# A message-passing layer on one core: destinations counted in groups of 14 tiles, and PE's five increments a batch joined into three

## The chip, the cores and the metric

The kernel runs on one core of a Trainium2 chip. The engines are named as in the profile: PE (TensorE, matmuls), PEld (its weight loads), DVE (VectorE), ACT (ScalarE), POOL (GpSimd) and SP (SyncE, which here only issues DMAs). The metric is the device time of one execution in microseconds (us); less is better.

## What is computed

There are N = 100000 nodes with 128 values each (`x`) and E = 50000 edges with a source, a destination and 64 values each (`edge_attr`). The edges come sorted by destination. The reference, cut to what matters:

```python
deg = jnp.maximum(jnp.zeros((n,)).at[dst].add(1.0), 1.0)
edge_weight = (deg[src] * deg[dst]) ** (-0.5)
edge_msg = relu(edge_attr @ W1e + b1e) @ W2e + b2e
messages = (x[src] + edge_msg) * edge_weight[:, None]
agg = segment_sum(messages, dst, num_segments=n)
combined = (1.0 + gin_eps) * x + agg
h = relu(combined @ W1n + b1n) @ W2n + b2n
out = h + x
out = out * rsqrt(mean(out * out, axis=-1) + RMS_EPS) * rms_w
return layernorm(x + out)
```

## The kernel before

Every engine has its own program, and semaphores order them. A producer's instruction increments a semaphore, and a consumer waits until it has reached a value. The edges are laid out as 128 partitions by T = 391 columns; a column of 128 edges is a tile, and TB = 4 tiles are a batch. CW = 392 is T filled up to whole batches, and there are 98 batches. The work has three stages.

**Counting.** The degree of every node is the number of edges that end in it. A node's number is split into a high part (its number over 128, HIGH = 782 values) and a low part (128 values). For each tile DVE writes a one-hot row of the high part for each edge into `oh_hi` (L818), ACT writes a row of signs for the low part into `steps` (L671), and PE multiplies the two and adds into two banks (L1108, L1109). `oh_hi` and `steps` have two buffers of 4 tiles each; PE increments `counted` after each group, and DVE and ACT wait for the group before the last (`need(dve, counted, b - 1)`). Behind it DVE copies the counts (`cnt`, L839, L840), turns them into digits, makes the lists of run lengths and destinations, and the edge stage begins.

**Edges.** Per batch, PE's `edge_step` runs in this order: a matmul that makes the hidden values of this batch (`bank<-eaT,w1e`, L1149), four transposes of the next batch's `edge_attr` (`turn_inputs`, L1140), 8 matmuls that look up the degrees of the sources of the first two tiles (`pick_counts`, half 0, L1131), the bias and the four matmuls that make the messages of the batch before (the mix, L1156, L1160), and 8 lookup matmuls for the other two tiles (half 1). Before, each of the five pieces ends in an increment of a semaphore of its own: `h_done`, `eaT_done`, `first_counted`, `m_done` and `second_counted`. ACT copies the transposed inputs (`eaT`, L685), makes `he` (L691), weighs the messages (`weights`, L698) and scales the finished sums (`scaled`, L713), for which it must wait until the scatter of four batches before has landed. DVE makes the one-hot rows for the lookups (`picks`, L843), reads the degrees out (`picked`, L925), adds `x[src]` to the messages (`msg`, L955) and adds up runs of one destination (`sums`, L945). POOL gathers `x[src]`, one indirect DMA per tile (L581), and scatters `scaled` into the aggregate in HBM, one indirect DMA per tile (L588). It issues 160 gathers ahead, waits until the aggregate has been filled with zeros (SP, L457), and then issues 390 scatters with the other 231 gathers beside the first 362 of them. The last run is added at the end (L609).

**Nodes.** The node stage then reads `x` and the aggregate in blocks and computes the rest of the reference.

The order on each engine is written out by hand; `run` unrolls a few steps, loops over the rest, and writes the last ones out again.

Of the kernel before, what the change touches and what calls it, by code (L numbers as in the profile page):

```python
# [47 lines left out]
def build(nc, x, src, dst, edge_attr, W1n, b1n, W2n, b2n, W1e, b1e, W2e, b2e, gin_eps, rms_w, out):  # L48
    f32 = mybir.dt.float32
    bf16 = mybir.dt.bfloat16  # L50
    f16 = mybir.dt.float16
    i32 = mybir.dt.int32
# [3 lines left out]
    P = 128  # L56
# [11 lines left out]
    BATCHES += BATCHES % 2  # L68
    CW = BATCHES * TB
    LAST_P = E - (P - 1) * T  # L70
    FIN_B, FIN_J = (T - 1) // TB, (T - 1) % TB
# [41 lines left out]
    with ExitStack() as ctx:  # L113
# [86 lines left out]
        hi_i = sb("hi_i", [P, T], i32)  # L200
        lo_i = sb("lo_i", [P, T], i32)
        src_hi_i = sb("src_hi_i", [P, CW], i32)
        src_lo_i = sb("src_lo_i", [P, CW], i32)
        oh_hi = sb("oh_hi", [P, 2, TB, HIGH], f16)
        steps = sb("steps", [P, 2, TB, P], f16)
        counting.close()
# [92 lines left out]
        picks_ready = sem("picks_ready")  # L299
        first_counted = sem("first_counted")  # L300
        second_counted = sem("second_counted")
# [4 lines left out]
        ds_ready = sem("ds_ready")  # L306
        eaT_done = sem("eaT_done")
        eaT_ready = sem("eaT_ready")
        h_done = sem("h_done")
        h_ready = sem("h_ready")  # L310
        m_done = sem("m_done")
        msg_ready = sem("msg_ready")
# [130 lines left out]
        def _(sp):  # L443
# [41 lines left out]
            def edge_loads(b):  # L485
                s, first, w, v = b % 2, b * EB * TB, min(EB * TB, T - b * EB * TB), ea_rows(b)

                def rows(lo, hi, n):
                    sp.dma_start(ea[lo:hi, s, 0:n, :].rearrange("p t d -> p (t d)"),
                                 bass.AP(edge_attr.tensor, (lo * T + first) * ED, [[T * ED, hi - lo], [1, n * ED]])  # L490
                                 ).then_inc(ea_in[s], 16)

                need(sp, eaT_done, (b - 1) * EB)
                if v == EB * TB:
                    rows(0, P, EB * TB)
                else:
                    rows(0, ROWS, w)
                    rows(ROWS, P - 1, w)
                    if v:
                        rows(P - 1, P, v)  # L500
# [146 lines left out]
        def _(act):  # L647
# [19 lines left out]
            def count_step(b, u):  # L667
                s = u % 2
                need(act, counted, b - 1)
                for j in range(TB):  # L670
                    act.activation(steps[:, s, j, :], iota_h[:, 0:P], ACT.Sign,  # L671
                                   bias=dst_step[:, bass.ds(at(b * TB + j), 1)]).then_inc(steps_ready, 1)

            run(act, BATCHES, 2, count_step)
            act.wait_ge(dst_in, 48)
# [6 lines left out]
            def take_inputs(b, u):  # L682
                act.wait_ge(eaT_done, at(b + 1))
                need(act, h_done, b - 1)
                act.activation(eaT[:, u % 2, :], ps[2][0:ED, :], ACT.Copy).then_inc(eaT_ready, 1)  # L685

            def edge_step(b, u):
                if live(b, BATCHES):
                    act.wait_ge(h_done, at(b + 1))
                    need(act, m_done, b - 1)  # L690
                    act.activation(he[:, u % 2, :], ps[3][:, :], ACT.Relu, bias=b1e_c[:, 0:1]).then_inc(h_ready, 1)  # L691
                m, r = b - 3, (u - 3) % 2
                if live(m, BATCHES):
                    act.wait_ge(msg_ready, at(m + 1))
                    act.wait_ge(ds_ready, at(m + 1))
                    need(act, summed, (m - 1) * TB)
                    for j in range(TB):
                        last = act.activation(weights[:, r, j, :], msg[:, r, j, :], ACT.Copy,  # L698
                                              scale=ds[:, r, j:j + 1])
                    last.then_inc(weighed, 1)  # L700
                if live(b + 1, BATCHES):
                    take_inputs(b + 1, u + 1)
                m, r = b - 2, (u - 2) % 2
                if live(m, BATCHES):
                    act.wait_ge(deg_ready, at(m + 1))
                    act.activation(ds[:, r, :], deg[:, (u - 2) % DR, :], ACT.Sqrt).then_inc(ds_ready, 1)
                m, r, q = b - 5, (u - 5) % 2, (u - 5) % SR
                if live(m, BATCHES):
                    need(act, scattered[q], m // SR * 16 * TB)
                    for j in range(plain(m) if isinstance(m, int) else TB):  # L710
                        t = m * TB + j
                        act.wait_ge(summed, at(t + 1))
                        act.activation(scaled[:, q, j, :], sums[:, r, j, :], ACT.Copy, scale=dd[:, bass.ds(at(t), 1)]  # L713
                                       ).then_inc(scaled_ready, 1)
# [70 lines left out]
        def _(dve):  # L785
# [16 lines left out]
            dve.wait_ge(dst_in, 48)  # L802
            dve.tensor_scalar(hi_i[:, :], dst_x[:, 1:T + 1], 7, None, ALU.arith_shift_right)
            link(dve.tensor_scalar(lo_i[:, :], dst_x[:, 1:T + 1], P - 1, None, ALU.bitwise_and))
            dve.tensor_copy(dst_hi[:, 0:T], hi_i[:, :])
            dve.tensor_scalar(dst_step[:, 0:T], lo_i[:, :], -1.0, 0.5, ALU.mult, ALU.add).then_inc(dst_cols, 1)
            dve.wait_ge(src_in, 48)
# [6 lines left out]
            def count_step(b, u):  # L814
                s = u % 2
                need(dve, counted, b - 1)
                for j in range(TB):
                    dve.tensor_scalar(oh_hi[:, s, j, :], iota_h[:, :], dst_hi[:, bass.ds(at(b * TB + j), 1)], None,  # L818
                                      ALU.is_equal).then_inc(high_hot, 1)

            run(dve, BATCHES, 2, count_step)
            dve.wait_ge(consts, 10)
# [9 lines left out]
            for k in range(1, 3):  # L832
# [3 lines left out]
                            ).then_inc(bias_ready, 1)  # L836
            dve.wait_ge(counted, BATCHES)
            dve.memset(cnt[:, HIGH:HCH * LOW], 0.0)
# [80 lines left out]
            def degree(b, j):  # L919
                if j == 0:  # L920
                    dve.wait_ge(first_counted, b + 1)
                    need(dve, ds_ready, b - DR + 1)
# [26 lines left out]
            def messages(b):  # L949
                s = b % 2  # L950
                short = 16 * (TB - 1 - FIN_J) if b == FIN_B else 0
                dve.wait_ge(xs_in[b % XS], (b // XS + 1) * 16 * TB - short)
                dve.wait_ge(m_done, b + 1)
                need(dve, weighed, b - 1)
                dve.tensor_tensor(msg[:, s, :, :].rearrange("p j d -> p (j d)"), ps[4 + s][:, :],  # L955
                                  xs[:, b % XS, :, :].rearrange("p j d -> p (j d)"), ALU.add).then_inc(msg_ready, 1)
# [136 lines left out]
        def _(pe):  # L1093
# [7 lines left out]
            def count_step(b, u):  # L1101
                s = u % 2
                for j in range(TB):
                    pe.wait_ge(high_hot, at(b * TB + j + 1))
                    pe.wait_ge(steps_ready, at(b * TB + j + 1))
                    first = isinstance(b, int) and b == 0 and j == 0
                    end = isinstance(b, int) and b == BATCHES - 1 and j == TB - 1
                    pe.matmul(ps[0][:, :], steps[:, s, j, :], oh_hi[:, s, j, 0:512], start=first, stop=end)  # L1108
# [3 lines left out]

            run(pe, BATCHES, 2, count_step, peel=1)
            pe.wait_ge(cnt_ready, 1)
# [9 lines left out]
            def pick_counts(b, s, half):  # L1124
# [3 lines left out]
                for j in range(TB // 2):  # L1128
                    tile = half * TB // 2 + j
                    for c in range(HCH):  # L1130
                        last = pe.matmul(ps[COUNTS[tile]][:, :], picks[:, s, c, tile * P:(tile + 1) * P],  # L1131
                                         digits[:, c, :, :].rearrange("p d l -> p (d l)"), start=c == 0,
                                         stop=c == HCH - 1)
                last.then_inc(second_counted if half else first_counted, 1)

            def turn_inputs(b, u):
                pe.wait_ge(ea_in[u // EB % 2], at(ea_loaded(b)))
                apart(pe, pe_passed)
                for j in range(TB):
                    last = pe.transpose(ps[2][0:ED, j * P:(j + 1) * P], ea[:, u // EB % 2, u % EB * TB + j, :],  # L1140
                                        ident[:, :])
                last.then_inc(eaT_done, 1)

            def edge_step(b, u):
                s, r = u % 2, (u - 1) % 2
                if live(b, BATCHES):
                    pe.wait_ge(eaT_ready, at(b + 1))
                    need(pe, h_ready, b)
                    pe.matmul(ps[3][:, :], w1e[:, :], eaT[:, s, :], start=True, stop=True).then_inc(h_done, 1)  # L1149
                if live(b + 1, BATCHES):  # L1150
                    turn_inputs(b + 1, u + 1)
                if live(b, BATCHES):
                    pick_counts(b, s, 0)
                if live(b - 1, BATCHES):
# [4 lines left out]
                    for j in range(TB):  # L1159
                        last = pe.matmul(ps[4 + r][:, j * P:(j + 1) * P], he[:, r, j * P:(j + 1) * P], w2e[:, :],  # L1160
                                         start=False, stop=j == TB - 1)
                    last.then_inc(m_done, 1)
                if live(b, BATCHES):
                    pick_counts(b, s, 1)

# [6 lines left out]
            pe.wait_ge(lists_ready, 1)  # L1172
            turn_inputs(0, 0)
            run(pe, BATCHES, 2 * EB, edge_step, tail=1, peel=EA_TAIL // (2 * EB) + 1)
# [63 lines left out]
```

## Time and profile before

| | |
|---|---|
| device time, median of 3 runs | 1629.56 us (1629.04 to 1629.70) |
| profiled execution, own time | 1628.5 us |
| its span | 1626.7 us |
| PE busy | 1380.0 us (85%) |
| DVE busy | 1292.4 us (79%) |
| ACT busy | 1050.5 us (65%) |
| POOL busy | 1309.0 us (80%) |
| mean granted clock of PE | 0.918 of full speed |

The busy shares are means over the span, and the stages have different limits. An engine's idle time counts only where somebody waits for that engine, so the rows further down go by stage, and show what each engine waited for.

### The profile page before, as it was taken

To read this page: it belongs to the slowest core of one execution; us is meant where nothing else is said; L and a number is where in the kernel's file an instruction comes from. 1 tells how busy PE (TensorE), PEld (TensorE's weight loads), DVE (VectorE), ACT (ScalarE), POOL (GpSimd) and SP (SyncE) were. 2 spreads that over 40 slices of the span, in tenths; PEclk is the share of its full clock that TensorE was granted. 3 is DMA by queue.
4 is the path that set the end of the run, shared out by engine and by line. 5 is a ranking of instruction groups with operands and counts; after the bars stand their busy time and mean duration, and the time that the engine had idled before them with its cause. 6 is when DMAs were issued, how large, how long until landed. Compare 5 with 4: busy or idle time off the path is not lost. (4 is left out here: it accounts for less than half of the span.)

```text
span 1626.7 us, 33826 instructions
## 1 busy us (share of the span) xinstructions
PE 1380.0 (85%) x7563; PEld 866.7 (53%) x7563; DVE 1292.4 (79%) x4160; ACT 1050.5 (65%) x3889; POOL 1309.0 (80%) x2146
## 2 busy tenths in 40 slices
PE   7995889888888788887887780499999999999993
PEld 4553445434444344444443340377777777777772
DVE  8999779667667666676676672099999999999997
ACT  8994245434443444344344342299999999999996
POOL 7777767777777777777777777369999999999997
PEclk9997899988998898999899895699999999999997
DMA  7888753222222222222222411436777777777763
GB/s 275 306 305 300 287 192 93 67 71 88 67 67 67 67 80 79 67 67 67 80 80 68 156 43 38 146 131 246 291 263 286 270 272 284 270 289 264 285 249 152
DMA packets 63860, 275.61 MB, mean 169 GB/s; under 512 B 17737, under 2 KB 20211, under 8 KB 39344
## 3 DMA queue, kind: packets, MB, share of 16 engines
q1 hardware_dynamic: 38066, 230.80, 38.3%
q0 software_dynamic: 25136, 43.60, 9.2%
q10 hardware_dynamic: 590, 0.53, 0.1%
q14 instruction: 53, 0.43, 0.1%
q8 instruction: 15, 0.25, 0.1%
HBM read 154.37 MB, written 128.19 MB: 174 GB/s over the span
## 5 line engine op out<-in xcount | busy, mean ns | idle before, releaser
L588 POOL DMA_INDIRECT agg_scratch<-scaled,sca_i x390 | 392.8, 1007 | 123.1 <-issue 106.3
L581 POOL DMA_INDIRECT xs<-in_x,src_x x391 | 392.6, 1004 | 120.0 <-issue 110.3
L1131 PE MATMUL bank<-digits,picks 128*128 128x512 f16 x1568 | 418.5, 415 | 0.0
L713 ACT ACTIVATE scaled<-sums,dd 128x128 f32<-128x128 f32 x390 | 124.5, 390 | 435.6 <-DMA agg_scratch<-scaled,sca_i 435.6
L622 POOL TENSOR_SCALAR xsc<-xn,rms 128x128 f32<-128x128 f32 x784 | 277.5, 371 | 61.3 <-DVE z L1074 18.9
L945 DVE SCALAR_TENSOR_TENSOR sums<-sums,cont,weights 128x128 f32<-128x128 f32 x391 | 135.3, 346 | 231.4 <-issue 213.4
L925 DVE SCALAR_TENSOR_TENSOR picked<-iota_h,src_lo,bank 128x512 f16<-128x512 f16 x392 | 288.5, 737 | 9.2 <-PE bank L1131 8.7
L761 ACT ACTIVATE squares<-res 128x128 f32<-128x128 f32 x784 | 259.0, 444 | 0.0
L1131 PEld LDWEIGHTS bank<-digits,picks 128*128 128x128 f16 x1568 | 165.3, 105 | 172.8 <-issue 51.0
L637 POOL TENSOR_SCALAR on<-z,neg_mean,rstd 128x128 f32<-128x128 f32 x564 | 244.7, 443 | 1.5 <-issue 1.5
L1188 PEld LDWEIGHTS bank<-w2n,hn 128*128 128x128 f32 x1568 | 205.8, 191 | 70.5 <-issue 64.6
L761 ACT ACTIVATION_READ_ACCUMULATOR squares<-res 128x1 f32 x784 | 226.7, 337 | 0.0
L1149 PE MATMUL bank<-eaT,w1e 64*128 64x512 f32 x196 | 122.0, 705 | 120.4 <-ACT eaT L685 120.4
L1188 PE MATMUL bank<-w2n,hn 128*128 128x128 f32 x1568 | 206.7, 275 | 0.4 <-ACT hn L748 0.4
L1211 PE MATMUL bank<-cT,w1n 128*128 128x512 f32 x392 | 201.2, 595 | 0.2 <-ACT cT L743 0.2
L1009 DVE TENSOR_TENSOR res<-bank,xn 128x512 f32<-128x512 f32 x196 | 133.0, 678 | 49.6 <-PE bank L1188 48.6
L1033 DVE BATCH_NORM_STATS2 stats<-z 128x6 f32<-128x128 f32 x784 | 168.8, 275 | 0.0
L843 DVE TENSOR_SCALAR picks<-highq,high_no 128x512 f16<-128x512 f16 x392 | 149.9, 384 | 20.3 <-PE bank L1131 12.2
L748 ACT ACTIVATE hn<-bank,b1n_c 128x512 f32<-128x512 f32 x196 | 160.2, 817 | 3.7 <-PE bank L1211 3.7
L743 ACT ACTIVATE cT<-bank 128x512 f32<-128x512 f32 x196 | 140.8, 719 | 27.7 <-PE bank L1204 27.7
L1204 PE MATMUL bank<-ident,ag 128*128 128x128 f32 x784 | 118.6, 274 | 31.0 <-DMA ag<-agg_scratch 31.0
L818 DVE TENSOR_SCALAR oh_hi<-iota_h,dst_hi 128x782 f16<-128x782 f16 x392 | 131.5, 418 | 3.3 <-PE bank L1109 3.3
(153 smaller groups left out, 2341.1 us busy)
## 6 DMA issues: line engine op xcount, KB each, us to landing
agg_scratch<-zeros SPq DMA_DIRECT2D x48, 1024.0 KB
xn<-in_x SPq DMA_DIRECT2D x48, 1024.0 KB, 8.8
out<-on SPq DMA_DIRECT2D x48, 1024.0 KB, 4.9
ag<-agg_scratch SPq DMA_DIRECT2D x47, 1024.0 KB, 6.8
highq<-src_high_scratch SPq DMA_DIRECT2D x24, 512.0 KB, 4.0
ea<-in_edge_attr SPq DMA_DIRECT2D x21, 512.0 KB, 3.7
xs<-in_x,src_x POOLq DMA_INDIRECT x391, 2.7
agg_scratch<-scaled,sca_i POOLq DMA_INDIRECT x390, 2.2
```

Of the source, the lines that this page charges most:

```text
L581: pool.indirect_dma_start(out=xs[:, b % XS, j, :], out_offset=None, in_=x, in_offset=bass.IndirectOffsetOnAxis(ap=src_x[:, t:t + 1], axis= ...
L588: pool.indirect_dma_start(out=agg_rows, out_offset=bass.IndirectOffsetOnAxis(ap=sca_i[:, t:t + 1], axis=0), in_=scaled[:, b % SR, j, :], i ...
L622: last = pool.tensor_scalar(xsc[:, s % 2, j, :], xn[:, xsl, h + j, :], rms[:, s, j:j + 1], 1.0, ALU.mult, ALU.mult)
L637: last = pool.tensor_scalar(on[:, o, h + j, :], z[:, v, j, :], neg_mean[:, v // SPB, h + j:h + j + 1], rstd[:, v // SPB, h + j:h + j + 1], ...
L748: act.activation(hn[:, s, :], ps[2 + s][:, :], ACT.Relu, bias=b1n_c[:, 0:1]).then_inc(hn_ready, 1)
L761: last = act.activation(squares[:, s, j, :], res[:, s, j, :], ACT.Square, accum_out=ssq[:, v // SPB, s * TB + j:s * TB + j + 1])
L843: return dve.tensor_scalar(picks[:, b % 2, c, :], highq[:, b // EB % 2, b % EB * W:(b % EB + 1) * W], high_no[:, c:c + 1], None, ALU.is_equal)
L925: return dve.scalar_tensor_tensor(picked[:, j, :, :], iota_h[:, 0:LOW].unsqueeze(1).to_broadcast([P, 2, LOW]), src_lo[:, b * TB + j:b * TB ...
L1033: last = dve.bn_stats(stats[:, (v // SPB) % 2, (v % SPB) * TB + j, :], z[:, v, j, :])
L1131: last = pe.matmul(ps[COUNTS[tile]][:, :], picks[:, s, c, tile * P:(tile + 1) * P], digits[:, c, :, :].rearrange("p d l -> p (d l)"), star ...
L1188: last = pe.matmul(ps[4 + s][:, j * P:(j + 1) * P], hn[:, s, j * P:(j + 1) * P], w2n[:, :], start=False, stop=j == TB - 1)
L1211: pe.matmul(ps[2 + s][:, :], w1n[:, :], cT[:, s, :], start=True, stop=True).then_inc(hn_done, 1)
```

## The change

The count of destinations takes groups of CG tiles in place of TB = 4. CG is the largest number up to 14 for which 392 tiles make an even number of groups: 14, so 28 groups in place of 98. `oh_hi` and `steps` grow to two buffers of 14 tiles. The buffer `lo_i` goes, and `hi_i` is used a second time in its place, so that the four small DVE steps ahead of the count each wait for the one before (`link`). In the edge stage PE's `h_done` and `eaT_done` become one semaphore `inputs_done`, incremented behind the transposes, and `first_counted` and `m_done` become one, `first_mixed`, incremented behind the mix; `second_counted` stays. What waited for one of the old ones waits for the new one.

```diff
+    CG = next(n for n in range(14, 0, -1) if CW % (2 * n) == 0)
...
-        lo_i = sb("lo_i", [P, T], i32)
...
-        oh_hi = sb("oh_hi", [P, 2, TB, HIGH], f16)
-        steps = sb("steps", [P, 2, TB, P], f16)
+        oh_hi = sb("oh_hi", [P, 2, CG, HIGH], f16)
+        steps = sb("steps", [P, 2, CG, P], f16)
...
-                need(sp, eaT_done, (b - 1) * EB)
+                need(sp, inputs_done, (b - 1) * EB)
...
-                act.wait_ge(eaT_done, at(b + 1))
-                need(act, h_done, b - 1)
+                act.wait_ge(inputs_done, at(b + 1))
                 act.activation(eaT[:, u % 2, :], ps[2][0:ED, :], ACT.Copy).then_inc(eaT_ready, 1)
...
-                    act.wait_ge(h_done, at(b + 1))
-                    need(act, m_done, b - 1)
+                    act.wait_ge(inputs_done, at(b + 2))
+                    need(act, first_mixed, b)
...
-            dve.tensor_scalar(hi_i[:, :], dst_x[:, 1:T + 1], 7, None, ALU.arith_shift_right)
-            link(dve.tensor_scalar(lo_i[:, :], dst_x[:, 1:T + 1], P - 1, None, ALU.bitwise_and))
-            dve.tensor_copy(dst_hi[:, 0:T], hi_i[:, :])
-            dve.tensor_scalar(dst_step[:, 0:T], lo_i[:, :], -1.0, 0.5, ALU.mult, ALU.add).then_inc(dst_cols, 1)
+            link(dve.tensor_scalar(hi_i[:, :], dst_x[:, 1:T + 1], 7, None, ALU.arith_shift_right))
+            link(dve.tensor_copy(dst_hi[:, 0:T], hi_i[:, :]))
+            link(dve.tensor_scalar(hi_i[:, :], dst_x[:, 1:T + 1], P - 1, None, ALU.bitwise_and))
+            dve.tensor_scalar(dst_step[:, 0:T], hi_i[:, :], -1.0, 0.5, ALU.mult, ALU.add).then_inc(dst_cols, 1)
...
                 need(dve, counted, b - 1)
-                for j in range(TB):
-                    dve.tensor_scalar(oh_hi[:, s, j, :], iota_h[:, :], dst_hi[:, bass.ds(at(b * TB + j), 1)], None,
+                for j in range(CG):
+                    dve.tensor_scalar(oh_hi[:, s, j, :], iota_h[:, :], dst_hi[:, bass.ds(at(b * CG + j), 1)], None,
                                       ALU.is_equal).then_inc(high_hot, 1)
...
-                    dve.wait_ge(first_counted, b + 1)
+                    dve.wait_ge(first_mixed, b + 1)
...
-                dve.wait_ge(m_done, b + 1)
+                dve.wait_ge(first_mixed, b + 2)
...
-                    pe.matmul(ps[3][:, :], w1e[:, :], eaT[:, s, :], start=True, stop=True).then_inc(h_done, 1)
+                    last = pe.matmul(ps[3][:, :], w1e[:, :], eaT[:, s, :], start=True, stop=True)
                 if live(b + 1, BATCHES):
-                    turn_inputs(b + 1, u + 1)
+                    last = turn_inputs(b + 1, u + 1)
                 if live(b, BATCHES):
-                    pick_counts(b, s, 0)
+                    last.then_inc(inputs_done, 1)
+                    last = pick_counts(b, s, 0)
...
-                    last.then_inc(m_done, 1)
+                last.then_inc(first_mixed, 1)
                 if live(b, BATCHES):
-                    pick_counts(b, s, 1)
+                    pick_counts(b, s, 1).then_inc(second_counted, 1)
```

The first place is DVE's program at the start of the count. Before, the four small steps and the first comparisons stand so; `dchain` is the semaphore of `link`:

```order
L803 TENSOR_SCALAR hi_i<-dst_x 128x391 [waits dst_in,dchain]
L804 TENSOR_SCALAR lo_i<-dst_x 128x391
L805 CAST dst_hi<-hi_i 128x391 [waits dchain]
L806 TENSOR_SCALAR dst_step<-lo_i 128x391
L808 TENSOR_SCALAR src_hi_i<-src_x 128x392 [waits src_in]
L809 TENSOR_SCALAR src_lo_i<-src_x 128x392
L818 TENSOR_SCALAR oh_hi<-iota_h,dst_hi 128x782 [waits dst_cols,iota_set]
L818 TENSOR_SCALAR oh_hi<-iota_h,dst_hi 128x782 x7
```

The changed kernel has in the same place, on the same engine:

```order
L800 TENSOR_SCALAR hi_i<-dst_x 128x391 [waits dst_in,dchain]
L801 CAST dst_hi<-hi_i 128x391 [waits dchain]
L802 TENSOR_SCALAR hi_i<-dst_x 128x391 [waits dchain]
L803 TENSOR_SCALAR dst_step<-hi_i 128x391 [waits dchain]
L805 TENSOR_SCALAR src_hi_i<-src_x 128x392 [waits src_in]
L806 TENSOR_SCALAR src_lo_i<-src_x 128x392
L815 TENSOR_SCALAR oh_hi<-iota_h,dst_hi 128x782 [waits dst_cols,iota_set]
L815 TENSOR_SCALAR oh_hi<-iota_h,dst_hi 128x782 x27
```

Two more of the small steps wait for the one before them, and 28 comparisons in place of 8 are issued ahead of the first wait for `counted`.

The second place is DVE's program in the edge stage, in the fourth unrolled batch, from the last `picks` of a batch to the first of the next. Before:

```order
L843 TENSOR_SCALAR picks<-highq,high_no 128x512
L937 RECIPROCAL deg<-deg 128x4 [waits deg_floored]
L945 SCALAR_TENSOR_TENSOR sums<-sums,cont,weights 128x128 [waits summed]
L925 SCALAR_TENSOR_TENSOR picked,deg<-iota_h,src_lo,bank 128x512 [waits ds_ready,first_counted]
L945 SCALAR_TENSOR_TENSOR sums<-sums,cont,weights 128x128 [waits summed]
L925 SCALAR_TENSOR_TENSOR picked,deg<-iota_h,src_lo,bank 128x512
L945 SCALAR_TENSOR_TENSOR sums<-sums,cont,weights 128x128 [waits summed]
L955 TENSOR_TENSOR msg<-bank,xs 128x512 [waits weighed,m_done,xs_in5]
L843 TENSOR_SCALAR picks<-highq,high_no 128x512 [waits second_counted,highq_in0]
```

The changed kernel, same engine and place:

```order
L840 TENSOR_SCALAR picks<-highq,high_no 128x512
L934 RECIPROCAL deg<-deg 128x4 [waits deg_floored]
L942 SCALAR_TENSOR_TENSOR sums<-sums,cont,weights 128x128 [waits summed]
L922 SCALAR_TENSOR_TENSOR picked,deg<-iota_h,src_lo,bank 128x512 [waits ds_ready,first_mixed]
L942 SCALAR_TENSOR_TENSOR sums<-sums,cont,weights 128x128 [waits summed]
L922 SCALAR_TENSOR_TENSOR picked,deg<-iota_h,src_lo,bank 128x512
L942 SCALAR_TENSOR_TENSOR sums<-sums,cont,weights 128x128 [waits summed]
L952 TENSOR_TENSOR msg<-bank,xs 128x512 [waits weighed,first_mixed,xs_in5]
L840 TENSOR_SCALAR picks<-highq,high_no 128x512 [waits second_counted,highq_in0]
```

No instruction moves there; the first `picked` of a batch waits for the mix in place of the first half of the lookups.

## Rows read from the trace of the kernel before

**Rows 1.** Windows: us; busy us (instructions) of PE, PEld, DVE, ACT, POOL; clock, DMA, GB/s

```profile
216.00:1033.00 817.00, 638.54 (x2833) 322.80 (x2832) 537.77 (x1749) 336.78 (x1033) 622.67 (x622) 0.88 0.25 76
1033.00:1627.00 594.00, 558.85 (x3720) 441.06 (x3720) 558.99 (x1825) 566.40 (x2411) 520.63 (x1349) 0.97 0.67 252
```

**Rows 2.** Waits of POOL, 4 to 1033 us: total us, times, longest us

```profile
POOL agg_scratch L588 <- issue: 106.3, 349, 0.3
...
POOL agg_scratch L588 <- DMA agg_scratch<-zeros: 4.6, 1, 4.6
```

**Rows 3.** Timeline of POOL: start us, us, engine, line, operation [idle before <-releaser]

```profile
215.05 1.03 POOL L581 DMA_INDIRECT xs<-in_x,src_x  x1 [0.30 <-issue]
220.69 1.03 POOL L588 DMA_INDIRECT agg_scratch<-scaled,sca_i  x1 [4.62 <-DMA agg_scratch<-zeros]
...
1031.13 0.98 POOL L588 DMA_INDIRECT agg_scratch<-scaled,sca_i  x1 [0.30 <-issue]
```

**Rows 4.** Waits of ACT, 222 to 1017 us

```profile
ACT scaled L713 <- DMA agg_scratch<-scaled,sca_i: 435.6, 89, 8.7
ACT he L691 <- PE bank L1149: 22.2, 9, 6.1
```

**Rows 5.** Timelines of DVE and PE around the count

```profile
12.54 1.43 DVE L818 TENSOR_SCALAR oh_hi<-iota_h,dst_hi 128x782 f16<-128x782 f16 x4 [3.03 <-PE bank L1109]
...
142.27 0.28 PE L1109 MATMUL bank<-oh_hi,steps 128*128 128x270 f16 x1
...
146.36 0.61 DVE L839 COPY cnt<-bank 128x512 f32<-128x512 f32 x1
```

**Rows 6.** Groups of the page: count, busy us, mean ns, idle before

```profile
L925 DVE SCALAR_TENSOR_TENSOR picked<-iota_h,src_lo,bank 128x512 f16<-128x512 f16 x392 | 288.5, 737 | 9.2 <-PE bank L1131 8.7
...
L843 DVE TENSOR_SCALAR picks<-highq,high_no 128x512 f16<-128x512 f16 x392 | 149.9, 384 | 20.3 <-PE bank L1131 12.2
```

**Rows 7.** Timeline of ACT: the first and the last plain `scaled`

```profile
207.18 1.27 ACT L713 ACTIVATE scaled<-sums,dd 128x128 f32<-128x128 f32 x4
...
1015.34 0.69 ACT L713 ACTIVATE scaled<-sums,dd 128x128 f32<-128x128 f32 x2 [3.87 <-DMA agg_scratch<-scaled,sca_i]
```

**Rows 8.** PE in the edge stage: timeline, then a window, then a wait

```profile
180.07 0.63 PE L1140 MATMUL bank<-ident,ea 128*64 128x128 f32 x4
180.53 1.89 PE L1131 MATMUL bank<-digits,picks 128*128 128x512 f16 x8
...
182.47 1.05 PE L1160 MATMUL bank<-w2e,he 128*128 128x128 f32 x8
...
186.70 1.89 PE L1131 MATMUL bank<-digits,picks 128*128 128x512 f16 x8
...
507.94 2.07 PE L1149 MATMUL bank<-eaT,w1e 64*128 64x512 f32 x2 [3.05 <-ACT eaT L685]
...
517.40 1.12 PE L1149 MATMUL bank<-eaT,w1e 64*128 64x512 f32 x2
...
508.00:512.00 4.00, 4.00 (x9) 1.55 (x10) 3.86 (x12) 0.00 (x1) 2.98 (x3) 0.50 0.43 162
...
PE bank L1149 <- ACT eaT L685: 119.3, 55, 4.4
```

**Rows 9.** POOL's indirect DMAs, 10 to 141, 165 to 215, 222 to 990 us

```profile
L581 POOL DMA_INDIRECT xs<-in_x,src_x x99 | 101.8, 1028 | 30.2 <-issue 30.2
...
L581 POOL DMA_INDIRECT xs<-in_x,src_x x40 | 37.9, 947 | 12.2 <-issue 11.9 <-ACT scaled L713 0.3
...
L588 POOL DMA_INDIRECT agg_scratch<-scaled,sca_i x359 | 362.2, 1009 | 109.4 <-issue 98.1 <-ACT scaled L713 11.3
L581 POOL DMA_INDIRECT xs<-in_x,src_x x229 | 227.9, 995 | 69.7 <-issue 61.5 <-ACT scaled L713 7.6 <-DVE msg L955 0.6
```

**Rows 10.** POOL's busy time in stretches of 100 us, the lowest and the highest

```profile
800.00:900.00 100.00, 76.56 (x77) 0.89 0.25 73
...
700.00:800.00 100.00, 76.86 (x77) 0.90 0.24 72
```

More of the change, by code:

```diff
@@ L299, in build @@
         picks_ready = sem("picks_ready")
-        first_counted = sem("first_counted")
+        first_mixed = sem("first_mixed")
         second_counted = sem("second_counted")
@@ L306, in build @@
         ds_ready = sem("ds_ready")
-        eaT_done = sem("eaT_done")
+        inputs_done = sem("inputs_done")
         eaT_ready = sem("eaT_ready")
-        h_done = sem("h_done")
         h_ready = sem("h_ready")
-        m_done = sem("m_done")
         msg_ready = sem("msg_ready")
@@ L669, in count_step @@
                 need(act, counted, b - 1)
-                for j in range(TB):
+                for j in range(CG):
                     act.activation(steps[:, s, j, :], iota_h[:, 0:P], ACT.Sign,
-                                   bias=dst_step[:, bass.ds(at(b * TB + j), 1)]).then_inc(steps_ready, 1)
-            run(act, BATCHES, 2, count_step)
+                                   bias=dst_step[:, bass.ds(at(b * CG + j), 1)]).then_inc(steps_ready, 1)
+            run(act, CW // CG, 2, count_step)
             act.wait_ge(dst_in, 48)
@@ L816, in count_step @@
                 need(dve, counted, b - 1)
-                for j in range(TB):
-                    dve.tensor_scalar(oh_hi[:, s, j, :], iota_h[:, :], dst_hi[:, bass.ds(at(b * TB + j), 1)], None,
+                for j in range(CG):
+                    dve.tensor_scalar(oh_hi[:, s, j, :], iota_h[:, :], dst_hi[:, bass.ds(at(b * CG + j), 1)], None,
                                       ALU.is_equal).then_inc(high_hot, 1)
-            run(dve, BATCHES, 2, count_step)
+            run(dve, CW // CG, 2, count_step)
             dve.wait_ge(consts, 10)
@@ L836, in _ @@
                             ).then_inc(bias_ready, 1)
-            dve.wait_ge(counted, BATCHES)
+            dve.wait_ge(counted, CW // CG)
             dve.memset(cnt[:, HIGH:HCH * LOW], 0.0)
@@ L1102, in count_step @@
                 s = u % 2
-                for j in range(TB):
-                    pe.wait_ge(high_hot, at(b * TB + j + 1))
-                    pe.wait_ge(steps_ready, at(b * TB + j + 1))
+                for j in range(CG):
+                    pe.wait_ge(high_hot, at(b * CG + j + 1))
+                    pe.wait_ge(steps_ready, at(b * CG + j + 1))
                     first = isinstance(b, int) and b == 0 and j == 0
-                    end = isinstance(b, int) and b == BATCHES - 1 and j == TB - 1
+                    end = isinstance(b, int) and b == CW // CG - 1 and j == CG - 1
                     pe.matmul(ps[0][:, :], steps[:, s, j, :], oh_hi[:, s, j, 0:512], start=first, stop=end)
@@ L1111, in count_step @@
                 last.then_inc(counted, 1)
-            run(pe, BATCHES, 2, count_step, peel=1)
+            run(pe, CW // CG, 2, count_step, peel=1)
             pe.wait_ge(cnt_ready, 1)
@@ L1133, in pick_counts @@
                                          stop=c == HCH - 1)
-                last.then_inc(second_counted if half else first_counted, 1)
+                return last
             def turn_inputs(b, u):
@@ L1141, in turn_inputs @@
                                         ident[:, :])
-                last.then_inc(eaT_done, 1)
+                return last
             def edge_step(b, u):
@@ L1172, in _ @@
             pe.wait_ge(lists_ready, 1)
-            turn_inputs(0, 0)
+            turn_inputs(0, 0).then_inc(inputs_done, 1)
             run(pe, BATCHES, 2 * EB, edge_step, tail=1, peel=EA_TAIL // (2 * EB) + 1)
```

## The prediction

> **What bounds the kernel now.** I read the busy time by stage first, then POOL's waits, then the timelines of POOL and of the engines that feed it, and last the durations of the operations that the change touches.
>
> The profiled execution took 1628.5 us: a span of 1626.7 us and 1.8 us around it. By stage [rows 1], the stretch from 216 to 1033 us is the edge stage, and from 1033 us to the end the node stage runs, whose code the change does not touch. In the edge stage POOL shows 622.67 us of 817 busy, 76%, which looks like an engine with room. It has none: in the list of its waits [rows 2] 349 of the 390 scatters have 0.3 us ahead of them with no releaser, which is how POOL issues an indirect DMA. The one real wait is 4.6 us, once, for the zeros of the aggregate.
>
> The timeline says the same [rows 3]. The last of the 160 gathers issued ahead starts at 215.05 us; the first scatter starts at 220.69 us, after that wait; the last scatter starts at 1031.13 us. Between the first and the last scatter stand 621 indirect DMAs (390 scatters, 231 gathers): 810.44 us over 620 intervals is 1.307 us each, one DMA of about 1.0 us and its 0.3 us. POOL is back to back. While gathers run beside scatters (231 beside 362), a batch of four scatters carries 4 x 593/362 = 6.55 DMAs, so POOL takes 8.56 us a batch. In the last 28 scatters, with no gathers, it takes some 4 x 1.307 = 5.2 us a batch.
>
> Everybody else waits for POOL. ACT sits 435.6 us, 89 times, until a scatter has landed before it may write `scaled` again [rows 4], 4.9 us a batch. So the edge stage ends when POOL has issued its DMAs, and it can end earlier only if POOL starts scattering earlier or issues faster.
>
> **The count of destinations in groups of 14.** PE, DVE and ACT are nearly in step here. DVE loses 3.03 us in one wait at the start, because the two buffers of 4 tiles are full while PE has hardly begun [rows 5]. With 28 tiles of room DVE does not stop there. Its copy of the counts, at 146.36 us, comes 3.8 us after PE's last count has ended (142.27 + 0.28 us), so DVE is the late one and can gain all 3.0 us. The links added ahead of the count (`hi_i` is used twice, so two more steps wait for each other) give back at most 2 x 0.384 us, if each costs a whole `picks` of wider rows [rows 6], and at least nothing; I take 0.4 us. Net: the chain of counts, lists and first batches ends 2.6 us earlier, bounds -0.8 to 3.0.
>
> What is that worth? The first `scaled` begins at 207.18 us [rows 7]. POOL issues early gathers until 216.1 us and waits for the zeros until 220.4 us. So the chain already ends 13 us ahead of the point where POOL can use it, and moving it to 204.6 us changes nothing: **0 us**. The zeros are what is late there, a row of transfers that SP issues one after another and that wait for nothing of the count; without them the gathers would still hold POOL until 216.1 us. In the other direction the cover is 13 us: the chain would have to come that much later to cost anything. Larger loop bodies (28 tiles in place of 8) are the one thing in this part that might slow it. The edge loop of PE is longer still, with 8 batches of 26 matmuls, and its steps follow without a gap at full clock [rows 8], so I take 0 for that.
>
> **Five increments joined into three.** PE's operations and their order stay; two increments a batch go. An increment alone cannot be seen in the trace. PE waits 119.3 us for ACT in 55 of some 90 batches [rows 8], so what PE saves is added to that wait. Bounds: nothing gained, and whatever the later signals cost.
>
> Two signals do come later.
>
> ACT's `he` waits for the four transposes behind its matmul, 0.63 us at full clock [rows 8]. Behind `he` are queued `weights` and `eaT`; `eaT` waited for these transposes before, too. ACT waited for this matmul 22.2 us in 9 batches [rows 4]; in the others it came late from its scatter wait. Cost on ACT 9 x 0.63, about 6 us in all, inside 435.6 us of idle time: 0.
>
> DVE's first two `picked` wait for the mix in place of the first half of the counts. At full clock the first half ends at 182.42 us and the mix at 183.52 us [rows 8]: 1.1 us later, double at half the clock. Queued behind on DVE are two sums, a message and then the next `picks`. Who waits for them? PE's first half of the next batch starts at 186.70 us, 3.2 us after the mix ended. DVE needs two `picked` of 0.737 us and one sum between them [rows 6], 2.2 us even if the sum took as long as a `picked`. PE's second half needs two `picked` more: behind the mix then stand two `picked`, three operations no longer than that, two `picks` of 0.384 us and two `picked`, at most 7 x 0.737 + 0.77 = 5.9 us, against 6.17 us of PE's full step (180.53 to 186.70). So PE waits for neither, and an unhindered step stays near 6.2 us, against POOL's 8.56. At the end POOL needs 5.2 us a batch for 7 batches. ACT is then ahead: its last plain `scaled` is done at 1016.0 us [rows 7], and POOL scatters it at 1031.13 us. Even 6.5 us a step would lose 7 x 1.3 = 9.1 us, less than these 15 us. Cost: **0 us**.
>
> **Sum.** 1628.5 + 0 + 0 = 1628.5 us for an execution like the profiled one, which lies 1.1 us below the median of the three runs, 1629.56. I forecast **1629.5 us**. A difference below 0.2% (3.3 us) counts as no change here.
>
> **Rivals.**
>
> 1. *POOL's DMAs slow down because DVE's rhythm moves (slower).* POOL's gathers took 1028 ns in the count, where DVE compares f16 rows without a break, and 947 ns after it [rows 9]. In the edge stage the same kind of comparison is `picks`, 4 x 0.384 us a batch, 18% of 8.56 us, so it should add some 0.18 x 81 = 15 ns to each DMA; this is in the 995 and 1009 ns now. After the change the `picks` fall otherwise against POOL's DMAs, since DVE's second part starts later. Twice as many meetings would cost 621 x 15 ns = 9 us: 1638.5 us. With every DMA at 1028 ns it would be 229 x 33 + 359 x 19 ns = 14 us, 1643.5 us. It decides from 5.2 ns a DMA on. Against it: the same number of `picks` is issued, and DVE drifts against POOL within the stage already, yet POOL's busy time in stretches of 100 us differs by 0.3 us only [rows 10], or 2.4 us over the stage. That is the spread that I give the forecast. Chance 0.06.
>
> The Trainium skill, on the page SBUF — State Buffer under "Who interferes with whom", says that a DVE operation in a two-port mode and a GpSimd instruction lock each other out for a whole instruction. By that rule a meeting would cost up to 0.384 us, and one in each of 621 DMAs 238 us; the trace, with 1009 ns on the mean, speaks for far less.
>
> 2. *PE becomes the bound (slower).* PE's clock is granted at half in parts of the edge stage: 0.50 from 508 to 512 us, after PE had waited 3.05 us, and the step that starts there took 9.46 us, from 507.94 to 517.40 us [rows 8], over POOL's 8.56. If the later signals lengthened PE's waits, more steps would run so. If all did, 97 x 0.9 = 87 us would come, 1717 us; it decides once the mean step is over 8.56 us, when 0.73 of the steps are like that one (6.17 and 9.46 mixed). Against it: PE loses no input by the working above, and ACT is 4 batches of `scaled` ahead of POOL while PE catches up. Chance 0.03.
>
> 3. *Something that holds POOL goes (faster).* If the shorter count let the zeros end earlier, at most the 4.6 us wait would go: 1624.9 us. The rhythm of rival 1 may also fall better: with no meetings, -9 us, 1620.5 us. For the first there is no mechanism in the trace. Chance 0.07 for both.
>
> That the change does not do what it says is no case of its own: if DVE's 3.03 us wait stayed, the time would be the same.
>
> **How the numbers follow.** Forecast, no change: 0.84. Rivals 0.06, 0.03 and 0.07. The range is the forecast with the drift of POOL and the spread of the runs, 1626.5 to 1633.0 us, a little over 8 in 10. Faster by over 0.2% 0.07, within 0.84, slower 0.09.
>
> **What would show it.** Right: DVE's long wait for PE at the start of the count is gone or small, the first `scaled` begins near 204.6 us, POOL still waits for the zeros until about 220.5 us, the last scatter starts near 1031 us, ACT's wait for scatters stays above 400 us, and DVE's `picked` shows more wait for PE's mix. Wrong: a wait of POOL for ACT longer than the 0.3 us, a mean of its DMAs changed by over 5 ns, a first scatter over 3 us off 220.7 us, or a node stage that differs from 594 us.

## The result: 52 us slower, nearly all of it in the stage that was not touched

The changed kernel takes 1681.76 us (median of 8 runs, 1680.22 to 1685.6), the kernel before 1629.72 us beside it. The ratio is 1.0323 with a 95% interval of 1.0312 to 1.0334. The forecast of no change was wrong.

The profiled execution has a span of 1682.1 us, 55.4 us more than before. The edge stage is as it was. These are the windows of the changed kernel, with the columns of [rows 1]; the second ends with the span:

```profile
216.00:1033.00 817.00, 633.77 (x2830) 321.35 (x2830) 537.22 (x1749) 336.42 (x1033) 623.37 (x621) 0.88 0.25 76
1033.00:1685.00 652.00, 576.56 (x3720) 453.91 (x3720) 557.12 (x1825) 568.56 (x2411) 521.02 (x1350) 0.95 0.61 230
```

POOL has 623.37 us of work from 216 to 1033 us, where it had 622.67. Its timeline shows the first and the last scatter:

```profile
221.47 1.03 POOL L586 DMA_INDIRECT agg_scratch<-scaled,sca_i  x1 [4.80 <-DMA agg_scratch<-zeros]
...
1033.00 0.98 POOL L586 DMA_INDIRECT agg_scratch<-scaled,sca_i  x1 [0.30 <-issue]
```

The first scatter is 0.8 us later than in [rows 3] and the last 1.9 us later. That leaves 53.5 of the 55.4 us behind the last scatter, in the node stage. In the second window DVE, ACT and POOL are busy for as long as before (557.12, 568.56 and 521.02 us against 558.99, 566.40 and 520.63), but the stage is longer, so they wait. PE is busy 17.7 us longer for the same 3720 matmuls, at a granted clock of 0.95 in place of 0.97; that is not what holds the stage, since PE itself waits for DVE there. This is what they wait for from 1100 to 1600 us; of these rows only POOL's wait for `z` stands in the list of the kernel before, with 6.7 us, and DVE's for PE, below:

```profile
POOL xsc L620 <- DVE z L1071: 61.5, 9, 7.6
...
ACT squares L758 <- DVE res L1006: 39.5, 9, 5.4
DVE bank L1022 <- issue: 39.4, 9, 5.2
PE bank L1182 <- DVE res L1006: 32.7, 9, 3.8
...
DVE res L1006 <- PE bank L1186: 12.5, 7, 2.2
DVE res L1006 <- ACT squares L758: 5.5, 3, 2.0
```

Everybody waits for DVE, nine times, and DVE itself waits nine times for nothing that the profile shows ("issue"), 4.4 us each. Kernel before, same window, DVE's whole list:

```profile
DVE res L1009 <- PE bank L1188: 1.6, 8, 0.3
```

The timeline of DVE in the changed kernel shows one of the nine places. The columns are those of [rows 3]:

```profile
1225.79 0.68 DVE L1071 TENSOR_TENSOR z<-bank,xsc 128x512 f32<-128x512 f32 x1
1228.57 0.69 DVE L1006 TENSOR_TENSOR res<-bank,xn 128x512 f32<-128x512 f32 x1 [2.10 <-PE bank L1186]
1229.18 0.23 DVE L1013 TENSOR_TENSOR apart<-stats 128x16 f32<-128x16 f32 x1
1229.33 0.18 DVE L1014 TENSOR_TENSOR within<-stats 128x16 f32<-128x16 f32 x1
1229.42 0.17 DVE L1015 TENSOR_TENSOR mean<-stats 128x16 f32<-128x16 f32 x1
1233.84 0.69 DVE L1022 TENSOR_TENSOR bank<-res,bank 128x512 f32<-128x512 f32 x1 [4.24 <-issue]
...
1279.73 0.69 DVE L1006 TENSOR_TENSOR res<-bank,xn 128x512 f32<-128x512 f32 x1 [1.94 <-PE bank L1186]
```

DVE stops twice, for 2.10 us ahead of L1006 and for 4.24 us ahead of L1022. The first of these is put down to PE, but PE had long delivered: the matmuls that made this `bank` are those that ran from 1224.31 to 1225.36 us, 3.2 us before L1006 started, by the order of the two banks that PE writes in turn. In experiment 6 below, the same wait of L1006 stands at "issue". The pair comes back every 51.2 us (1228.57 to 1279.73). That is one pass of DVE's node loop: the loop holds 16 steps in the program, and in the kernel before 16 steps take 45.3 us, from one of these rows to the other:

```profile
1184.39 0.17 DVE L1016 TENSOR_TENSOR apart<-stats 128x16 f32<-128x16 f32 x1
...
1229.72 0.17 DVE L1016 TENSOR_TENSOR apart<-stats 128x16 f32<-128x16 f32 x1
```

The loop runs 10 passes and so branches back 9 times; 9 x 5.9 us are 53 us, the loss. What DVE waits for is its own program; so far that is a suspicion, which the experiments test. The DMA queues from 1250 to 1560 us (queue, kind: packets, MB, share) have one queue in the kernel before, and a second one in the changed kernel, which carries instructions:

```profile
q1 hardware_dynamic: 11727, 85.46, 72.8%
```

```profile
q1 hardware_dynamic: 10405, 75.67, 64.7%
q14 instruction: 30, 0.25, 0.2%
```

30 packets in 310 us, or six passes, are five fetches of 8 KB a pass. The kernel before fetches nothing there. Over the span the page counts 53 such packets in the kernel before and 98 in the changed kernel; the difference is 45, five for each of the nine branches:

```profile
q14 instruction: 53, 0.43, 0.1%
```

```profile
q14 instruction: 98, 0.80, 0.2%
```

The loop is the same in both programs: 276 instructions, counted in the built program. What differs is where it lies. In the kernel before 2293 instructions of DVE stand ahead of it, in the changed kernel 2353. The 60 are the larger groups: 20 comparisons more ahead of the count's loop, and 20 comparisons with their 20 address instructions more in it.

### The profile page after: what moved, and what is told of

Same layout as the page of the kernel before. It is cut to its first block and busy times, and to the rows that moved or that the text cites. A ratio compares the mean times of both kernels' runs of the same rounds, so it can differ in the third digit from the quotient of the medians.

```text
span 1682.1 us, 33371 instructions
## 1 busy us (share of the span) xinstructions
PE 1395.0 (83%) x7563; PEld 878.4 (52%) x7563; DVE 1289.3 (77%) x4160; ACT 1044.4 (62%) x3889; POOL 1309.8 (78%) x2146
## 5 line engine op out<-in xcount | busy, mean ns | idle before, releaser
L586 POOL DMA_INDIRECT agg_scratch<-scaled,sca_i x390 | 393.5, 1009 | 123.3 <-issue 107.2
L922 DVE SCALAR_TENSOR_TENSOR picked<-iota_h,src_lo,bank 128x512 f16<-128x512 f16 x392 | 288.6, 737 | 29.7 <-PE bank L1158 23.5
L758 ACT ACTIVATE squares<-res 128x128 f32<-128x128 f32 x784 | 236.7, 330 | 39.5 <-DVE res L1006 39.5
L1186 PEld LDWEIGHTS bank<-w2n,hn 128*128 128x128 f32 x1568 | 213.3, 198 | 67.9 <-issue 61.6
L1186 PE MATMUL bank<-w2n,hn 128*128 128x128 f32 x1568 | 214.3, 282 | 0.4 <-ACT hn L745 0.4
L1006 DVE TENSOR_TENSOR res<-bank,xn 128x512 f32<-128x512 f32 x196 | 132.8, 678 | 65.6 <-PE bank L1186 59.5
L758 ACT ACTIVATION_READ_ACCUMULATOR squares<-res 128x1 f32 x784 | 174.6, 223 | 0.0
L1022 DVE TENSOR_TENSOR bank<-res,bank 128x512 f32<-128x512 f32 x196 | 133.7, 682 | 39.7 <-issue 39.4
L745 ACT ACTIVATE hn<-bank,b1n_c 128x512 f32<-128x512 f32 x196 | 138.4, 706 | 3.4 <-PE bank L1209 3.4
L740 ACT ACTIVATE cT<-bank 128x512 f32<-128x512 f32 x196 | 119.4, 609 | 27.9 <-PE bank L1202 27.8
```

Of the source, the lines that this page charges most:

```text
L586: pool.indirect_dma_start(out=agg_rows, out_offset=bass.IndirectOffsetOnAxis(ap=sca_i[:, t:t + 1], axis=0), in_=scaled[:, b % SR, j, :], i ...
L745: act.activation(hn[:, s, :], ps[2 + s][:, :], ACT.Relu, bias=b1n_c[:, 0:1]).then_inc(hn_ready, 1)
L758: last = act.activation(squares[:, s, j, :], res[:, s, j, :], ACT.Square, accum_out=ssq[:, v // SPB, s * TB + j:s * TB + j + 1])
L922: return dve.scalar_tensor_tensor(picked[:, j, :, :], iota_h[:, 0:LOW].unsqueeze(1).to_broadcast([P, 2, LOW]), src_lo[:, b * TB + j:b * TB ...
L1186: last = pe.matmul(ps[4 + s][:, j * P:(j + 1) * P], hn[:, s, j * P:(j + 1) * P], w2n[:, :], start=False, stop=j == TB - 1)
```

## The experiments

**Theory.** DVE's program is fetched in blocks of 8 KB, 128 instructions by the tests below. A loop that lies over three blocks is kept; one that lies over four is fetched again in every pass. In the changed kernel the second stall, ahead of L1022, stands 8 to 10 instructions behind the loop's start, so by the theory a block begins there. Then the loop has its first 8 to 10 instructions in one block, 256 in the next two, and the last 10 to 12 in a fourth. In the kernel before it starts 58 to 60 instructions behind a border and ends within its third block.

**Rivals.** The larger groups or the later signals slow the node stage in some other way; or both do a part.

The Trainium skill, on the page Runtime: NRT & Kernel Launch under "Instruction fetch mechanics", says that a taken branch to a place outside the window of fetched instructions forces a DMA fetch before the engine goes on. The nine stalls and the 45 fetches agree with it.

**1. The changed kernel with its loop moved.** 20 idle increments, in the 39 us in which DVE waits between the two stages:

```diff
+            for _ in range(20):
+                dve.sem_inc(sp_passed, 1)
             dve.tensor_copy(ps[6][:, :].rearrange("p (j d) -> p j d", d=D),
```

> The changed kernel with 20 semaphore increments that nobody waits for, on DVE, between the edge stage and the node stage, where DVE has 39 us to wait. They move DVE's node loop by 20 instructions and change nothing else. Theory (place of the loop): the changed kernel lost its 52 us because DVE's program grew by 60 instructions ahead of the node loop, so that the loop's 276 instructions lie over one more block of 128 and are fetched again in every pass; moved by 20, the loop starts just behind a block's border again, DVE's waits of 4 to 5 us in the fourth instruction group of each pass go, and the time is 1629.5 us within 0.2% of the kernel before. Rival 1 (the later signals or the larger groups slow the node stage in some other way): nothing they do is undone, so 1680 to 1684 us stay. Rival 2 (part of each): between 1635 and 1675 us.

Measured: 1633.21 us (1629.66 to 1635.45, 11 runs) beside 1631.16 us for the kernel before, ratio 1.0013 (1.0004 to 1.0022). 50 of the 52 us are back with nothing undone. From 1100 to 1600 us DVE's list of waits holds one row again, and over the span there are 53 instruction packets:

```profile
DVE res L1008 <- PE bank L1188: 1.8, 8, 0.3
```

What is left of the change, 0.13%, is inside the 0.2% that counted as no change. Its interval of 0.04 to 0.22% does not hold zero, and no run shows where this rest of some 2 us comes from.

**2. The kernel before with only its loop moved.** The same lines with 60 increments, in the kernel before.

> The kernel before with 60 idle semaphore increments on DVE between the edge and the node stage: neither the groups of 14 nor the joined increments, only the loop's place of the changed kernel. Theory (place of the loop): DVE stalls once a pass as in the changed kernel, five 8 KB instruction fetches a pass, 1678 to 1686 us. Rival 1 (groups or signals): 1629 to 1631 us, as the 60 increments lie in DVE's wait.

Measured: 1685.31 us (1684.48 to 1685.89), ratio 1.0332 (1.0316 to 1.0348). Neither part of the change is in this kernel, and it has the whole loss, with the stall at the same operation and the same 30 packets from 1250 to 1560 us:

```profile
DVE bank L1027 <- issue: 39.2, 9, 4.8
...
q14 instruction: 30, 0.25, 0.3%
```

With experiment 1 this says that the groups are guilty only in that they made the program 60 instructions longer.

**3. The joined increments without the larger groups.** Groups of 4 tiles in the changed kernel; the reused buffer stays too:

```diff
-    CG = next(n for n in range(14, 0, -1) if CW % (2 * n) == 0)
+    CG = TB
```

> The changed kernel with groups of 4 tiles again, so the joined increments and the reused buffer alone; DVE's program has the length of the kernel before. Theory (place of the loop): no stall, and the later signals lie in ACT's and DVE's idle time: 1629.5 us within 0.2%. Rival 1a (the joined increments bring the loss): 1680 us. Rival 1b (the groups bring it): 1629.5 us too; it is told apart by the kernel before with 60 idle increments.

Measured: 1632.11 us (1630.14 to 1633.81, 11 runs), ratio 1.0006 (0.9997 to 1.0015): no change. The later signals cost 0.15% at most, and DVE's program has the length of the kernel before again.

**4. How long is a block?** 128 increments in the changed kernel, in the place of the 20.

> The changed kernel with 128 idle increments on DVE ahead of the node loop, which moves the loop by exactly one 8 KB fetch (128 instructions of 64 bytes). If the border that the loop crosses comes every 128 instructions, the loop lies over blocks as in the changed kernel and 1678 to 1688 us stay; if it comes every 256 instructions, the loop now fits, and the time is 1629 to 1632 us. Rival 1 (groups or signals): 1680 to 1684 us as well.

Measured: 1685.12 us (1684.16 to 1686.33), ratio 1.0335 (1.0319 to 1.0351). Moved by 128 instructions the loop crosses a border again, at the same operation:

```profile
DVE bank L1024 <- issue: 38.1, 9, 4.6
```

So the borders come every 128 instructions or a part of that (experiment 9 excludes the parts); 128 are one 8 KB packet at 64 bytes each. The page of the Trainium skill named above gives blocks of 16 KiB, 256 instructions, and a window of two; by that the loop would have fitted here, and the measurement decides against it.

**5 and 6. Where the fourth block begins.** 46 and 52 increments in the kernel before.

> The kernel before with 46 idle increments ahead of DVE's node loop. In the changed kernel DVE's stall stands some 8 to 10 instructions behind the loop's start, so a block of 128 begins there; counted back, the loop of the kernel before starts 58 to 60 instructions behind a border, and its 276 instructions end inside its third block. With 46 more they start at 104 to 106 and end at 380 to 382 of 384, still three blocks. Theory (three blocks are kept, a fourth throws the first out): no stall, 1629 to 1633 us. Rival (any move towards the border costs a part): between 1640 and 1680 us.

> The same with 52 increments, 6 more than in the run before it: the loop starts at 110 to 112 behind a border and its last 2 to 4 instructions lie in a fourth block. Theory (three blocks are kept): the whole loss at once, five fetches a pass and 1678 to 1688 us. Rival (the loss grows with what lies over the border): under 1645 us.

Measured: 1630.22 and 1681.34 us, one run each. Six instructions make 51 us, the whole loss at once. With 46 there is no such wait; with 52 DVE's list from 1100 to 1600 us reads:

```profile
DVE res L1011 <- issue: 32.5, 9, 5.7
DVE z L1076 <- issue: 23.0, 9, 2.6
```

The second stall has moved on to `z`, which stands where the border now lies, some 17 instructions behind the loop's start. The two together are 55.5 us; the changed kernel's three rows above make 57.4.

**9 and 10. The other side.** 4 and 10 increments in the changed kernel.

> The changed kernel with 4 idle increments ahead of DVE's node loop. Its loop starts 118 to 120 instructions behind a border, now 122 to 124: four blocks still. Theory (three blocks are kept): 1677 to 1687 us, and DVE's stall moves 4 instructions forward in the pass, from the operation behind the small sums (the product with the weights) to one ahead of it. Rival (any move repairs it): near 1630 us.

> The same with 10 increments: the loop starts 0 to 2 instructions behind the next border and needs three blocks. Theory (three blocks are kept): 1627 to 1633 us and no instruction fetch in the later passes. Rival (only larger moves repair it): 1677 to 1687 us.

Measured: 1682.65 and 1626.57 us, one run each, beside 1628.55 us. Four instructions leave the loop over four blocks, ten put its start behind the border. With four the stall stands ahead of `apart`, three operations earlier in the pass than `bank` (L1022 above), as a border four instructions nearer to the loop's start would have it:

```profile
DVE apart L1015 <- issue: 40.6, 9, 5.0
```

This run also shows that no border comes every 64 instructions or a smaller part of 128: its loop starts 64 instructions further on than that of the kernel before (60 by the change, 4 here), so it would lie over such blocks in the same way, and one loses the 52 us and the other does not. The run with 10 increments came out 2 us below the kernel before; in it POOL waited 1.72 us for the zeros, in place of 4.62, and scattered from 218.52 us on, which would account for that.

What no run varies is the length of the loop. That it is the fourth block that costs, and not a start some 18 instructions or fewer ahead of a border, rests on the place of the change: 276 instructions leave room for 108 ahead of them in three blocks, and the loss sets in between 104 and 112.

**7 and 8. Two zero fills under way.** The kernel with its loop moved by 20, and the kernel before, each with one line more:

```diff
-        agg_zeroed = sems("agg_zeroed", 1)
+        agg_zeroed = sems("agg_zeroed", 2)
```

> The changed kernel with DVE's node loop moved by 20 instructions, and besides SP may have two zero fills of the aggregate under way in place of one. POOL waits 4.8 us for the zeros ahead of its first scatter; behind it only its own early gathers, which end near 216 us, are left. If the zeros are what holds POOL and DMA has room, the first scatter starts near 217 us and 3 to 5 us go, 1626 to 1629 us where the kernel before has 1631. If DMA is full (0.8 of its share is busy there), the zeros or the gathers only get slower and nothing changes, within 0.1%. The earlier count should add nothing to either.

> The kernel before with two zero fills under way in place of one. Whatever this gives in the changed kernel with its loop moved, it gives here too, 3 to 5 us or nothing, if the groups of 14 and the joined increments are worth nothing even when the zeros do not hold POOL. If the count's earlier end were worth something then, this kernel would be slower than that one by up to 2.6 us.

Measured: 1625.44 us (1624.4 to 1626.75), ratio 0.9976 (0.9966 to 0.9985), and 1624.74 us (1624.05 to 1625.49), ratio 0.9974 (0.9965 to 0.9984), beside 1628.85 us. They are 3.4 and 4.1 us faster. The kernel with the earlier count is the slower of the two by 0.7 us; its first scatter starts at 216.53 us. In the second POOL goes from its last early gather to its first scatter without a wait:

```profile
214.17 0.94 POOL L581 DMA_INDIRECT xs<-in_x,src_x  x1 [0.30 <-ACT scaled L713]
215.42 1.03 POOL L588 DMA_INDIRECT agg_scratch<-scaled,sca_i  x1 [0.30 <-issue]
```

The 4.6 us of [rows 2] were real time, and the zeros held them. The earlier count gains nothing even here, since POOL's own gathers end after the first `scaled` either way. The kernel before with two fills beats both kernels of the case.

## Why the prediction was wrong

**What held.** POOL sets the edge stage: its DMAs took 1011 and 996 ns where they took 1009 and 995 [rows 9], and neither the clock nor DVE's rhythm moved anything (rivals 1 and 2 did not come). These are the waits of the changed kernel from the count and the edge stage, DVE's, ACT's, PE's and DVE's again:

```profile
DVE oh_hi L815 <- PE bank L1106: 0.8, 1, 0.8
...
ACT scaled L710 <- DMA agg_scratch<-scaled,sca_i: 434.2, 88, 7.9
ACT he L688 <- PE bank L1137: 30.8, 8, 11.8
...
PE bank L1146 <- ACT eaT L682: 123.8, 58, 5.2
...
DVE picked L922 <- PE bank L1158: 23.5, 26, 1.7
```

DVE's wait at the start of the count fell from 3.03 us [rows 5] to 0.8. The first `scaled` begins at 205.34 us where 204.6 was forecast, 1.8 us earlier than in [rows 7]:

```profile
205.34 1.26 ACT L710 ACTIVATE scaled<-sums,dd 128x128 f32<-128x128 f32 x4
```

ACT waits 8.6 us longer for PE than in [rows 4], about 6 were worked out, and all of it vanishes in the 434 us that it waits for scatters. DVE's `picked` now waits for the mix, 23.5 us in all, and POOL does not notice. With the loop moved back (experiment 1) or the groups undone (3), the sum of the prediction, zero and zero, is met to 0.13% and 0.06%.

**The step that failed** is in its second paragraph: "the node stage runs, whose code the change does not touch". It was taken for "whose time does not change", and the node stage got no term in the sum and no rival. The code of a loop is the same only as text. The change made DVE's program 60 instructions longer ahead of the loop, and the experiments 2 and 4 to 6 show that its place alone costs 51 to 54 us.

The prediction did come near it: "Larger loop bodies (28 tiles in place of 8) are the one thing in this part that might slow it". But it asked only whether the larger loop fits, and looked at PE to answer. It did not ask what lies behind the longer program. The question needed DVE: its node loop of 276 instructions is longer than two blocks and so fits into three at some places only. Three blocks hold 384, so it may start up to 384 - 276 = 108 instructions behind a border, which experiments 5 and 6, 9 and 10 enclose: by this working it is kept at 109 of 128 places and fetched again at the other 19. A change that moves such a loop at random has by this estimate about one chance in seven to hit one of these.

The trace before could not give that price, since no stall of this kind is in it. It did show that the loop was kept: the instruction queue has packets early in the node stage and none from 1250 to 1560 us. The prediction's own tests name the miss: "a node stage that differs from 594 us" was among what would show it wrong, and it is 649 us.

Rival 3 was right on what holds POOL, the zeros, and near on their price: it gave 4.6 us at most, and experiments 7 and 8 measured 3.4 to 4.1. It was also right that this change does not touch them.

## What to carry to other kernels

Unchanged code can change its time when it moves. Before a change is costed, count the instructions that it adds to each engine ahead of that engine's later loops, and look at how each loop then lies over the blocks in which instructions are fetched; for this loop on DVE, longer than two blocks and shorter than three, the place decided between nothing and some 6 us a pass. A stall at the same instruction in every pass, with "issue" as its releaser and packets in the instruction queue beside it, points to a loop that does not fit: move it by a few idle instructions in a wait, or shorten it, before the change itself is judged.

## What the runs showed of the hardware

DVE's instructions come in fetches of 8 KB (30 packets, 0.25 MB), and moving a loop by 128 instructions brings the same picture back (experiment 4). A loop of 276 instructions over three blocks is fetched no more after its first passes; over four it needs five fetches a pass. That would fit four blocks that are held, one of them fetched ahead; this was not tested by itself. The loss comes all at once between 46 and 52 instructions of shift (1630.22 and 1681.34 us). Each backward branch costs about 5.9 us, in two pieces: one at the loop's start and one where the first border lies. Idle semaphore increments on DVE in a wait were not to be seen in the time: with 20 of them the ratio to the kernel before is 1.0013, with 46 the time is 1630.22 us beside 1628.85.
